# First mixture of experts on tokens sorted by expert, with its routing inside the attention before it

## What was changed

The dense m0 block is gone, and its work is spread over four blocks.

- xa0 (prep): GpSimd splits the weights of the eight experts into high and low parts in 16 of the 32 periods, and SP stores them in HBM (8 x 1 MB). SP also writes zeros over 71 blocks of 512 rows (256 KB each) in HBM.
- sa (route): the logits, the two best experts and their gates are worked out for two slots at a time. Each token gets a row number for each of its two experts, by a count of the tokens before it (small matmuls with a triangle of ones). GpSimd scatters H to these rows by indirect transfers of 128 rows, four for each slot, six periods behind. The block has four periods more.
- experts (m0): 23 tiles of 512 sorted rows; for each, SP reads the number of its expert and of its block from a table in SBUF, and loads 1 MB of split weights and 256 KB of rows. A tile is turned one step ahead of its matmuls, goes through the 24 matmuls, and its results are turned back and stored over its rows.
- xa1 (merge): GpSimd gathers the two results of each token, four indirect transfers for each slot, VectorE weighs and adds them and takes the layer norm, GpSimd scales by g2 and adds to X. The block has two periods more, ahead of the others.

In all attention blocks three VectorE forms are replaced: two tensor_scalar by scalar_tensor_tensor and one tensor_copy by tensor_tensor. The bias b2 is added to X by GpSimd in sa.

```diff
+            def blank_rows(n):
+                whole = prep["rows"].shape[0]
+                sp.wait_ge(blank_ready, 1)
+                for i in range(whole * (n - 2) // (N - 2), whole * (n - 1) // (N - 2)):
+                    sp.dma_start(prep["rows"][i], blank[:, :]).then_inc(blanked, 16)
...
+            def split_part(i):
+                pool.wait_ge(raw_in[i % 2], 16 * (i // 2 + 1))
+                after(pool, part_out[i % 2], 16 * (i // 2))
+                src, to = raw[:, i % 2, :], parts[:, i % 2, :, :]
+                nc.gpsimd.tensor_tensor(to[:, 0, :], src, env.zero[:, 0:1].to_broadcast([P, BANK]),
+                                        ALU.add).then_inc(part_high, 1)
+                pool.wait_ge(part_high, i + 1)
+                nc.gpsimd.tensor_tensor(to[:, 1, :], src, to[:, 0, :], ALU.subtract).then_inc(part_ready, 1)
+            def scatter(n):
+                pool.wait_ge(pos_ready, n // 2 + 1)
+                for k in range(nb):
+                    for c in range(2):
+                        b = nb * n + k
+                        nc.gpsimd.indirect_dma_start(route["to"], bass.IndirectOffsetOnAxis(ap=env.pos[:, b, c:c + 1], axis=0),
+                                                     H[:, b, :], None).then_inc(env.scattered, 16)
+            def gather(n):
+                after(pool, y_merged, n - 1)
+                for k in range(nb):
+                    for c in range(2):
+                        b = nb * n + k
+                        nc.gpsimd.indirect_dma_start(ya[:, n % 2, k, c, :], None, merge["from"],
+                                                     bass.IndirectOffsetOnAxis(ap=env.pos[:, b, c:c + 1], axis=0)
+                                                     ).then_inc(y_in[n % 2], 16)
+            def merge_rstd(n):
+                pool.wait_ge(stats3_ready, n + 1)
+                chain.link(nc.gpsimd.tensor_tensor(veps3[:, :], mv3[:, :, 1], env.eps[:, 0:1].to_broadcast([P, nb]), ALU.add))
+                nc.gpsimd.tensor_tensor(rstd3[:, :], veps3[:, :], env.minus_half[:, 0:1].to_broadcast([P, nb]),
+                                        ALU.pow).then_inc(rstd3_ready, 1)
+            def merge_add(n):
+                pool.wait_ge(zm_ready, n + 1)
+                x = X[:, nb * n:nb * n + nb, :]
+                chain.link(nc.gpsimd.tensor_tensor(zm[:, :, :], zm[:, :, :], gm[:, :].unsqueeze(1).to_broadcast([P, nb, P]),
+                                                   ALU.mult))
+                nc.gpsimd.tensor_tensor(x, x, zm[:, :, :], ALU.add).then_inc(x_merged, 1)
             def head_rstd(n):
...
+                if merge and has(p + 4):
+                    merge_rstd(p + 4)
                 if norm and has(p - 2):
                     tail_rstd(p - 2)
+                if merge and has(p + 5):
+                    gather(p + 5)
+                if route and has(p - 6):
+                    scatter(p - 6)
+                if prep and 0 <= p < 2 * prep["w1"].shape[0]:
+                    split_part(p)
...
+                if route and has(p + 3):
+                    add_b2(p + 3)
+                if merge and has(p + 4):
+                    merge_add(p + 4)
+            if route:
+                pool.wait_ge(env.scattered, 16 * 2 * NB)
...
-                    mm = nc.vector.tensor_scalar(to, X[:, nb * n + k, :], mv[:, n % 2, k, 0:1],
-                                                 rstd[:, n % 2, k:k + 1], ALU.subtract, ALU.mult)
+                    mm = nc.vector.scalar_tensor_tensor(to, X[:, nb * n + k, :], mv[:, n % 2, k, 0:1],
+                                                        rstd[:, n % 2, k:k + 1].to_broadcast([P, P]),
+                                                        ALU.subtract, ALU.mult)
...
-                nc.vector.tensor_copy(to[:, :, 0:4], m4).then_inc(nm_high, 1)
+                nc.vector.tensor_tensor(to[:, :, 0:4], m4, env.zero[:, 0:1].unsqueeze(2).to_broadcast([P, 4, 4]),
+                                        ALU.add).then_inc(nm_high, 1)
...
-                    mm = nc.vector.tensor_scalar(to, base, mv2[:, n % 2, k, 0:1], rstd2[:, n % 2, k:k + 1],
-                                                 ALU.subtract, ALU.mult)
+                    mm = nc.vector.scalar_tensor_tensor(to, base, mv2[:, n % 2, k, 0:1],
+                                                        rstd2[:, n % 2, k:k + 1].to_broadcast([P, P]),
+                                                        ALU.subtract, ALU.mult)
...
+            def route_read(n):
+                dve.wait_ge(logits_full, n + 1)
+                if n == 0:
+                    dve.wait_ge(r_in, 16 * n_r)
+                u, o = nb * (n % 2), LOGITS + nb * R8 * (n % 2)
+                nc.vector.tensor_copy(lg[:, u:u + nb, :], psT[:, o:o + nb * R8].rearrange("t (j e) -> t j e", e=R8)
+                                      ).then_inc(lg_ready, 1)
+            def route_pick(q):
+                link, tt = chain.link, nc.vector.tensor_tensor
+                dve.wait_ge(lg_ready, 2 * q + 2)
+                for src, top, mine in ((lg, m1, k1), (l2, m2, k2)):
+                    if src is l2:
+                        link(nc.vector.scalar_tensor_tensor(l2[:, :, :], k1[:, :, :], 3.0 * NEG, lg[:, :, :],
+                                                            ALU.mult, ALU.add))
+                    link(nc.vector.tensor_reduce(top[:, :], src[:, :, :], AX.X, ALU.max))
+                    link(tt(t1[:, :, :], src[:, :, :], top[:, :].unsqueeze(2).to_broadcast(by_expert), ALU.is_ge))
+                    link(tt(t1[:, :, :], t1[:, :, :], rank[:, :].unsqueeze(1).to_broadcast(by_expert), ALU.mult))
+                    link(nc.vector.tensor_reduce(r1[:, :], t1[:, :, :], AX.X, ALU.max))
+                    link(tt(mine[:, :, :], t1[:, :, :], r1[:, :].unsqueeze(2).to_broadcast(by_expert), ALU.is_equal))
+                after(dve, ew_ready, q)
+                tt(gap[:, :], m2[:, :], m1[:, :], ALU.subtract).then_inc(gap_ready, 1)
+                after(dve, prefix_full, q)
+                tt(kb[:, :, :], k1[:, :, :], k2[:, :, :], ALU.add).then_inc(picked, 1)
+            def route_count(q):
+                link, tt = chain.link, nc.vector.tensor_tensor
+                dve.wait_ge(prefix_full, q + 1)
+                dve.wait_ge(hT_ready, min(2 * q + 3, N))
+                link(tt(rk[:, :, :], psT[:, COUNTS:COUNTS + RB * R8].rearrange("t (j e) -> t j e", e=R8),
+                        env.base[:, :].unsqueeze(1).to_broadcast(by_expert), ALU.add))
+                link(tt(env.base[:, :], env.base[:, :], psT[:, TOTALS:TOTALS + R8], ALU.add))
+                nc.vector.memset(env.scratch[:, :], 0.0).then_inc(prefix_read, 1)
+            def route_place(q):
+                link, tt = chain.link, nc.vector.tensor_tensor
+                mine_all = slice(RB * q, RB * q + RB)
+                for c, mine in ((0, k1), (1, k2)):
+                    link(tt(t1[:, :, :], mine[:, :, :], rk[:, :, :], ALU.mult))
+                    link(nc.vector.tensor_reduce(pf[:, :, c], t1[:, :, :], AX.X, ALU.add))
+                nc.vector.tensor_copy(env.pos[:, mine_all, :], pf[:, :, :])
+                dve.wait_ge(ew_ready, q + 1)
+                link(nc.vector.tensor_scalar(gap[:, :], ew[:, :], 1.0, None, ALU.add))
+                link(nc.vector.reciprocal(env.wab[:, 0, mine_all], gap[:, :]))
+                tt(env.wab[:, 1, mine_all], env.wab[:, 0, mine_all], ew[:, :], ALU.mult).then_inc(pos_ready, 1)
+            def merge_sum(n):
+                link = chain.link
+                dve.wait_ge(y_in[n % 2], 64 * (n // 2 + 1))
+                after(dve, x_merged, n)
+                for k in range(nb):
+                    b = nb * n + k
+                    mm = nc.vector.scalar_tensor_tensor(zm[:, k, :], ya[:, n % 2, k, 0, :], env.wab[:, 0, b:b + 1], H[:, b, :],
+                                                        ALU.mult, ALU.add)
+                link(mm)
+                for k in range(nb):
+                    b = nb * n + k
+                    mm = nc.vector.scalar_tensor_tensor(zm[:, k, :], ya[:, n % 2, k, 1, :], env.wab[:, 1, b:b + 1],
+                                                        zm[:, k, :], ALU.mult, ALU.add)
+                mm.then_inc(y_merged, 1)
+                dve.wait_ge(y_merged, n + 1)
+                apart(nc, env)
+                for k in range(nb):
+                    mm = nc.vector.bn_stats(stats3[:, k, :], zm[:, k, :])
+                link(mm)
+                apart(nc, env)
+                for k in range(nb):
+                    mm = nc.vector.bn_aggr(mv3[:, k, :], stats3[:, k, :])
+                mm.then_inc(stats3_ready, 1)
+            def merge_norm(n):
+                dve.wait_ge(rstd3_ready, n + 1)
+                for k in range(nb):
+                    mm = nc.vector.tensor_scalar(zm[:, k, :], zm[:, k, :], mv3[:, k, 0:1], rstd3[:, k:k + 1],
+                                                 ALU.subtract, ALU.mult)
```

(200 more changed lines are left out.)

241 lines of the change are left out of this document (236 added, 5 removed).

## The computation

```python
x = x + xattn0(layernorm(x), ctx)       # 16 differential heads, 120 context rows per sequence
x = x + ffn0(layernorm(x))              # below
x = x + xattn1(layernorm(x), ctx)
x = ffn1(layernorm(x)) + x              # 4 layers of a mixture, 4 experts, top 2

def ffn0(x):
    o = causal_self_attention(x) @ w_o
    h = layernorm(x + o, g1, b1)
    probs = softmax(h @ wg)             # 8 experts
    topv, topi = top_k(probs, 2); topv = topv / topv.sum(-1)
    w = (topv[..., None] * one_hot(topi, 8)).sum(-2)
    h1 = gelu(einsum('bsd,edf->ebsf', h, w1) + bb1)     # every expert, 128 -> 512
    y = einsum('ebsf,efd->ebsd', h1, w2) + bb2          # 512 -> 128
    return layernorm(h + einsum('ebsd,bse->bsd', y, w), g2, b2)
```

## The kernel as it stood

| | |
|---|---|
| time, median of 3 | 2146.31 us (2145.48 to 2149.24) |
| the profiled execution's own time | 2144.86 us |
| its span in the trace | 2143.1 us |
| busy: TensorE matmul, VectorE, ScalarE, GpSimd | 2012.8, 1649.0, 1457.8, 975.8 us |
| mean granted TensorE clock | 0.964 of full speed |
| bytes moved by DMA | 76.41 MB, 36 GB/s on average |

### One profiled run, no edit

The page is one execution under the profiler, slowest core; times in us unless marked ns, Lnnn a source line. Parts: engine busy times, 40 slices in busy tenths (PEclk is TensorE's granted clock), DMA queues, the critical chain, the costliest instruction groups (busy, mean ns, idle before and its releaser), DMA issues. The chain is left out here.

```text
span 2143.1 us, 43536 instructions
## 1 busy us (share of the span) xinstructions
PE 2012.8 (94%) x15392; PEld 1479.0 (69%) x15392; DVE 1649.0 (77%) x3905; ACT 1457.8 (68%) x2669; POOL 975.8 (46%) x1120
## 2 busy tenths in 40 slices
PE   6999999799986999999599978999999999999998
PEld 3555555466655888888466656778877887777776
DVE  4888887478857888888579957777877887787775
ACT  2666666155535888888356645778877887788886
POOL 3444443245530444434445432664465346544443
PEclk9999999699997999999789987999999999999999
DMA  2000000000003111111100002111121112111111
GB/s 58 8 8 8 8 8 2 18 3 3 2 2 112 45 45 51 45 45 45 33 13 12 9 12 70 61 50 45 50 60 52 43 60 60 41 40 40 51 53 57
DMA packets 64054, 76.41 MB, mean 36 GB/s; under 512 B 8864, under 2 KB 34592, under 8 KB 63840
## 3 DMA queue, kind: packets, MB, share of 16 engines
q1 hardware_dynamic: 63840, 73.63, 11.3%
HBM read 71.12 MB, written 2.49 MB: 34 GB/s over the span
## 5 line engine op out<-in xcount | busy, mean ns | idle before, releaser
L1157 DVE TENSOR_TENSOR m_hp<-m_h,m_hp 128x512 fp32r<-128x512 f32 x768 | 625.6, 830 | 227.2 <-ACT m_hp L1055 222.0
L967 POOL TENSOR_TENSOR m_yT<-m_yT,m_yg 128x512 f32<-128x512 f32 x152 | 241.8, 1591 | 485.1 <-DVE m_yg L1170 485.1
L1053 ACT ACTIVATE m_h<-m_psR,m_b1f 128x512 f32<-128x512 f32 x512 | 355.3, 694 | 154.8 <-PE m_psR L1286 124.2
L1055 ACT ACTIVATE m_hp<-m_psR,m_b1f 128x512 fp32r<-128x512 f32 x512 | 352.4, 688 | 0.0
L1284 PE MATMUL m_psR<-m_xe,m_ws 128*128 128x512 f32 x768 | 316.9, 413 | 0.0
L363 ACT ACTIVATE xa_E<-xa_psB 120x512 f32<-120x512 f32 x384 | 208.5, 595 | 145.1 <-PE xa_psB L628 145.1
L1284 PE MATMUL m_psY<-m_hp,m_ws 128*128 128x512 f32 x768 | 302.8, 394 | 2.3 <-DVE m_hp L1157 2.3
L1286 PE MATMUL m_psR<-m_xe,m_ws 128*128 128x512 f32 x768 | 304.5, 396 | 0.0
L1285 PE MATMUL m_psR<-m_xe,m_ws 128*128 128x512 f32 x768 | 303.5, 395 | 0.0
L1286 PE MATMUL m_psY<-m_hp,m_ws 128*128 128x512 f32 x768 | 302.9, 394 | 0.0
L1285 PE MATMUL m_psY<-m_hp,m_ws 128*128 128x512 f32 x768 | 300.7, 392 | 0.0
(11 more groups left out here) (201 smaller groups left out, 3764.0 us busy)
## 6 DMA issues: line engine op xcount, KB each, us to landing
m_gs<-m_gd SPq DMA_DIRECT2D x192, 256.0 KB, 3.2
m_raw<-in_m_w SPq DMA_DIRECT2D x48, 256.0 KB, 3.8
out_x<-X SPq DMA_DIRECT2D x8, 256.0 KB, 3.7
xa_cx<-in_ctx SPq DMA_DIRECT2D x32, 60.0 KB, 1.8
xa_cx<-in_ctx SPq DMA_DIRECT2D x16, 120.0 KB, 2.2
xa_wT<-in_xa_w SPq DMA_DIRECT2D x2, 256.0 KB, 2.7
m_gd<-m_gT SPq DMA_DIRECT2D x32, 8.0 KB
X<-in_x SPq DMA_DIRECT2D x1, 256.0 KB, 2.8
```

The lines of the kernel that those rows point to most:

```text
L967: tt(yT[:, k % 2, :], yT[:, k % 2, :], yg[:, e % 2, :], ALU.add).then_inc(y_summed, 1)
L1053: nc.scalar.activation(h32[:, f, :], psR[:, f, :], GELU, bias=bias)
L1055: nc.scalar.activation(hp[:, g % 2, HI, f, :], psR[:, f, :], GELU, bias=bias).then_inc(h_ready, 1)
L1157: nc.vector.tensor_tensor(hp[:, g % 2, LO, f, :], h32[:, f, :], hp[:, g % 2, HI, f, :], ALU.subtract).then_inc(hlo_ready, 1)
```

## On the chip

New time over old: 0.9828, so faster.

The changed kernel takes 2109.01 us, the median of three runs (2107.8 to 2113.59), against 2146.31 us before: a ratio of 0.9828 (95% interval 0.9801 to 0.9855), 37 us less. The forecast was 2005 us, 141 us less. The profiled execution took 2113.59 us, its span is 2111.8 us.

The account below looks back on a forecast made before the run. TensorE was taken to bound the kernel where the change acts. From 2146 us, m0 saves 239, sa adds 41, xa1 50 and xa0 8, giving 2006 us; predicted 2005 us, likely within 1945 to 2060 us.

Parts of the forecast that it names:

- The mixture: In m0, 64 dense steps become 23 tiles of 6.2 us, 143 us; m0 falls from 409 to about 170 us.
- filling and draining: In m0, filling the stage (table, first weights, first turn) and draining it were put at 27 us.
- GpSimd or VectorE becomes the bound at about 14 us: In xa1, merging adds 2.5 us to VectorE and 7 to 8 us to GpSimd per 12 us slot: 30 us.
- The transfers: In xa1, four gathers a slot on GpSimd were put at 1.2 us each.
- strongest way to end slower: 128 transfers at 4 us each make GpSimd bound sa and xa1; about 2190 us; slower by over 0.2%: 0.04.
- the two periods ahead: In xa1, the two added periods at the start of the block were put at 20 us.
- 1.6 us more a slot: In sa, turning, logits and counting add this to TensorE, which has no room: 26 us over 16 slots.
- Normalizations should shorten: In sa, normalizations of 0.84 us beside GpSimd's work should shorten, so VectorE's small routing operations nearly fit.

## Afterwards

### Why the prediction was wrong

The sign was right and the size was not: 37 us came where 141 us were forecast. The main cause: the mixture's saving of 244 us was real, but 209 us of it were given back in the two attentions, 116 us in the cross attention behind the mixture and 93 us in the self-attention ahead of it. The added instructions stand in the in-order queues of VectorE and GpSimd, which hand work to each other and to TensorE several times in a slot, and there they lengthen a chain of waits: in the cross attention a slot (two of the 32 sequences, 16 slots to a block) came to 18.4 us, though no engine was busy for more than 15.1 us of it.

- **The mixture was priced rightly.** 64 dense steps became 23 tiles; the prediction put the block at 170 us, and it took 164.9 us, or 169.6 us with the table that is worked out ahead of it. That the sum came so close is partly luck: a tile took 6.46 us where 6.2 us were estimated, 6 us more in all, and filling and draining some 21 us with the table, where 27 us were put.
- **The step that failed is "GpSimd or VectorE becomes the bound at about 14 us".** It took the slot of the second cross attention for the busy time of its busiest engine. The busy times were about right: per slot 14.0 us of VectorE and 12.7 us of GpSimd. The slot took 18.4 us, and TensorE, busy 15.1 us at a mean granted clock of 0.81, had gaps too. The Trainium skill ("Perfetto Trace Analysis", section "Identifying the Most-Contended Engine") says to take the engine with the highest occupancy for the bottleneck. For this slot the measurement decides otherwise: no occupancy accounts for it. What accounts for it is a round over VectorE and GpSimd, read from the trace: 6.8 us of VectorE from its sum of the gathered rows to the statistics of the closing normalization, 7.9 us of GpSimd over a reciprocal root, four gathers, a masked copy and the next root, 1.35 us of VectorE's normalization, 2.2 us of GpSimd's additions, on which the next sum waits: 18.5 us with the steps between. The prediction had no wait of one engine for another in it.
- **Order set what the same work cost.** With the same arithmetic and the same transfers a slot took 18.4 us as changed, 17.2 us with the row sum moved behind the closing normalization's statistics and the gathers at the end of GpSimd's period, 15.9 us with the gathers moved there alone, and 20.5 us with the sum moved alone, because a reciprocal root then stood behind four gathers. Part of it is what stands beside the sum: its first two instructions took 2.09 us as changed and 2.93 us with sum and gathers moved, both beside GpSimd's masked copies, and 0.64 us with the gathers moved alone. The kernel took 2109.0, 2078.8 (where the count of tokens in the self-attention was moved too), 2069.4 (where the scatters were moved too) and 2116.9 us.
- **The transfers were priced rightly and still mean little alone.** They hold GpSimd 5.0 us a slot (4.8 us forecast), and they stand in the round of 18.5 us. Handing them to SP as plain transfers, without the sorting, shortened the slot by 0.8 us in the order of the change, since GpSimd then idled 4.4 us a slot until TensorE and ScalarE had caught up; in the order with the sum moved they were worth 5.5 us. The forecast's strongest way to end slower, 4 us for a transfer, did not come.
- **The merge's arithmetic and the filling were mis-sized.** With the arithmetic left out and the gathers kept, the cross attention took 280.8 us in place of 344.2 us, 63 us; the whole block's rise was forecast at 50 us. Of that, 20 us were put for the two periods ahead. The closing normalization of the first slot came 107.4 us after the block's start, 56.5 us before the change, so that the filling of the pipeline cost 51 us of the 116; the distances between the slots cost 60 us, where 30 us were put.
- **The self-attention was taken to be bound by TensorE, with 1.6 us more a slot.** TensorE was busy 118 of 140 us in the steady stretch. A slot went from 13.8 us (the forecast's 13.3 us took 80 us for six slots, where 5.8 had passed) to 18.6 and 20.7 us in turn. Without GpSimd's scatters the block still took 326.0 us, 64.5 us more than before, so that most of its loss is not the transfers. Counting the tokens ahead of VectorE's normalization took away TensorE's wait of 4.1 us in every second slot and 9.9 us of the block. The end was missed: behind the last slot's closing normalization the block is 36 us longer, 20 us of it for 16 scatters that GpSimd has left when the attention is done.
- **"Normalizations should shorten" failed.** In the self-attention they took 0.97 us in the new form, 0.84 us before. They still stand beside GpSimd's work. The new forms show no cost either: no run takes them back, but the first attention has them too and took 382.4 us (382.9 us before), and once the merging is over two slots of the cross attention take 12.2 and 11.4 us, where they took 12.0 and 11.4 us before.
- **TensorE's granted clock went down with the waits.** It was 0.81 on average in the steady slots of 18.4 us and 1.00 before; with the sum moved and the transfers plain it was 0.97 at 15.0 us a slot. In one slot of the changed kernel it was 0.50 (1.2 GHz) in the 2.8 us behind a 3.1 us wait of TensorE, and 1.00 (2.4 GHz) in a stretch of 7 us that began 0.5 us later. The round that sets the slot holds no TensorE instruction, so that the clock does not make the 18.4 us. With the transfers taken from GpSimd it has, by my estimate, 2 us of the 17.6 us of a slot. It wasn't tried by itself.

What stays open: how the 64.5 us that the self-attention keeps without its scatters divide between the amount of routing work and its places in the queues. The trace tells only where they lie: 5 us ahead of the first slot's closing normalization, 41 us between the first and the last, 18 us behind it (23 us now: 11 us until the last of the routing and 12 us to the experts' first load, with their table). Moving one piece of the routing gave 9.9 us; the others were not moved. Nor is it known how far order alone could bring the cross attention below 15.9 us a slot.

### What to carry to other kernels

Where in-order engines hand work to each other several times a period, price an added instruction by what stands behind it in its queue and who waits for that, not by the room its engine has: follow one period round, from each wait to what ended it, before adding up busy times. Work placed behind the last handover of a period was cheaper here, but moving one piece can put a short handover behind a long one, so the whole round has to be read again. A test that takes work away tells its price in that order alone.

### What the runs showed of the hardware that was not expected

Two of VectorE's 128x128 operations with two tensors in SBUF as inputs took 2.09 us beside two masked copies of GpSimd, which took 2.08 us together, and 0.64 us beside indirect transfers. The Trainium skill ("SBUF — State Buffer", section "SBUF: two separate sides") tells of a port pair that VectorE and GpSimd share as an exclusive lock, for VectorE operations with two SBUF inputs too; the trace agrees with it by these numbers. The replacement of the scalar form (one tensor as input) by one with two tensors did not free the normalization from GpSimd's copies: in the cross attention two of them took 1.26 us beside a copy of 0.99 us in the older form, 1.35 us beside one of 0.98 us in the new one, and 0.61 us in the new one where GpSimd stood idle.

An indirect transfer of 128 rows of 512 bytes held GpSimd 0.98 us (gathers) and 0.99 us (scatters), with 0.3 us between two. Writing 71 blocks of zeros and splitting the weights into 8 MB of parts during the first attention cost nothing: its block took 382.4 us, 382.9 us before.
